# Two fused graph layers rebuilt on per-node scalars, with five split chunks in each

## What was changed

The vector-wide sums of the epilogues (squares, products with biases, the attention score) are replaced: TensorE gets extra matmul columns that deliver dot products per node, ScalarE sums squares with its accumulator, and VectorE works on 128x4 or 128x8 scalars. The arctanh is taken from two logarithms. Waits name the step that they need instead of the last one. The gated pass splits five chunks instead of four, with 5 half-chunk buffers instead of 4; the hyperbolic pass has 10 instead of 8. In the hyperbolic pass the stages move to other chunks. In the diff below, "..." stands for lines left out; removed helpers are in the listing above.

```diff
 HALVES = 2 * CHUNKS
-HALF_QT, HI_BUFS, GRU_HI_BUFS = QT // 2, 8, 4
-WHOLE_CHUNKS = {GRU: (0, 1, 2, 5), HYPER: (0, 1, 7)}
-GRU_SPLIT_AT = ((3,), (4,), (6,), (7,))
-GRU_LO_AT = ((3,), (4,), (6,), (7,))
+HALF_QT, HI_BUFS, GRU_HI_BUFS = QT // 2, 10, 5
+MLP_HI_BUFS = 8
+WHOLE_CHUNKS = {GRU: (0, 1, 7), HYPER: (0, 1, 7)}
+SIDES = 4
...
             def gru_embed(b):
                 pe.wait_ge(act_part, b * 2 + 2)
-                for k, o in ((W_EMBED, e[1]), (W_TOP, e[2])):
+                if not isinstance(b, int) or b > 0:
+                    pe.wait_ge(nodes_ready, b)
+                for k, o in ((W_EMBED, e[5]), (W_TOP, e[2])):
                     for q in range(QT):
                         s = slice(q * P, (q + 1) * P)
-                        last = mm(o[:, s], t[5][:, s], weight(k))
+                        mm(o[:, s], t[5][:, s], weight(k))
+                for q in range(QT):
+                    last = mm(e[3][:, q * SIDES:(q + 1) * SIDES], t[5][:, q * P:(q + 1) * P],
+                              side_w[:, 0:SIDES])
                 last.then_inc(mm_done, 1)
             def hyper_out(b):
                 pe.wait_ge(agg_copied, b + (BLOCKS + 1))
                 for q in range(QT):
+                    mm(e[1][:, q:q + 1], sqT[:, q * P:(q + 1) * P], ones[:, 0:1])
+                for q in range(QT):
+                    at = QT + 2 * q
+                    mm(e[1][:, at:at + 2], aggT[:, q * P:(q + 1) * P], side_w[:, SIDES:])
+                for q in range(QT):
                     s = slice(q * P, (q + 1) * P)
-                    mm(e[0][:, s], aggT[:, s], weight(W_BOT))
-                for q in range(QT):
-                    last = mm(e[1][:, q:q + 1], sqT[:, q * P:(q + 1) * P], ones[:, 0:1])
+                    last = mm(e[0][:, s], aggT[:, s], weight(W_BOT))
                 last.then_inc(mm_done, 1)
             def hyper_score(b):
                 pe.wait_ge(score_made, b + 1)
-                to_nodes(e[2], t[4], score_turned)
+                for q in range(QT):
+                    last = mm(e[2][:, q * P:(q + 1) * P],
+                              score[:, q:q + 1].to_broadcast([P, P]),
+                              ident[:, :])
+                last.then_inc(score_turned, 1)
...
@@ -425,7 +446,7 @@
                 return {0: first, 2: second, 4: third}
             slots = [{0: gru_msg, 1: gru_gates, 4: gru_turn, 6: gru_turn_back, 7: gru_embed},
-                     {1: hyper_out}, {}]
+                     {0: hyper_out}, {}]
             slots += [mlp_slots(r) for r in range(ROUNDS)]
@@ -443,7 +464,7 @@
                     run_slot(p, b - 1, c)
                 elif p:
                     run_slot(p - 1, BLOCKS - 1, c)
-                if p == HYPER and c == SCORE_SLOT and (not isinstance(b, int) or b > 1):
+                if p == HYPER and c == 4 and (not isinstance(b, int) or b > 1):
                     hyper_score(b - 2)
...
             def gru(b, lifting=None, splitting=True):
-                def round_at(place):
-                    for c in GRU_SPLIT_AT[place] if splitting else ():
+                def round_at(c):
+                    if splitting:
                         round_chunk(GRU, b + 1, c)
                 aggregated(GRU, b)
                 nc.scalar.activation(aggT[:, :], acc[:, b % 2, :], ACT.Copy).then_inc(agg_copied, 1)
-                lift_small(lifting, 1, ACT.Sqrt)
                 act.wait_ge(mm_done, mm_before(GRU, b) + 1)
                 nc.scalar.activation(t[0][:, :], e[0][:, :], ACT.Relu,
                                      bias=cols[:, C_MSG:C_MSG + 1]).then_inc(act_part, 1)
-                round_at(0)
-                lift_small(lifting, 2, ACT.Ln)
-                round_at(1)
-                lift_small(lifting, 3, ACT.Tanh)
+                round_at(2)
+                if lifting is not None:
+                    lift_angle(lifting)
+                round_at(3)
                 act.wait_ge(mm_done, mm_before(GRU, b) + 2)
                 for g in range(2):
                     last = nc.scalar.activation(t[1 + g][:, :], e[1 + g][:, :], ACT.Sigmoid,
                                                 bias=bias_rz[:, g:g + 1])
                 last.then_inc(gate_rz, 1)
+                round_at(4)
                 act.wait_ge(gate_lin, b + 1)
                 nc.scalar.activation(t[3][:, :], t[1][:, :], ACT.Tanh,
                                      bias=cols[:, C_IH + 2:C_IH + 3]).then_inc(gate_new, 1)
-                round_at(2)
-                round_at(3)
-                small(gru_norm_ask(b), ACT.Sqrt)
+                round_at(5)
+                norms(b)
+                round_at(6)
+                log_pair(b)
                 act.wait_ge(ln_out, b + 1)
                 nc.scalar.activation(x_gru[:, bass.ds(b * QT, QT), :].rearrange("p q f -> p (q f)"),
                                      t[4][:, :], ACT.Copy)
-                lift_small(lifting, 5, ACT.Ln)
                 act.wait_ge(mm_done, mm_before(GRU, b) + 4)
-                nc.scalar.activation(t[5][:, :], e[0][:, :], ACT.Copy).then_inc(act_part, 1)
+                nc.scalar.activation(t[5][:, :], e[1][:, :], ACT.Copy).then_inc(act_part, 1)
                 act.wait_ge(mm_done, mm_before(GRU, b) + 5)
-                nc.scalar.activation(lift[0], e[1][:, :], ACT.Copy).then_inc(w_copied, 1)
+                for q in range(QT):
+                    last = nc.scalar.activation(t[0][:, q * P:(q + 1) * P], e[5][:, q * P:(q + 1) * P],
+                                                ACT.Square, accum_out=y_sq[:, q:q + 1])
+                last.then_inc(y_squared, 1)
+                sides = side[:, bass.ds(b, 1), :, :].rearrange("p b k q -> p (b k) q")
+                nc.scalar.activation(sides, e[3][:, 0:QT * SIDES].rearrange("p (q k) -> p k q", q=QT),
+                                     ACT.Copy)
+                act.wait_ge(y_squared, b + 1)
+                nc.scalar.activation(y_root[:, :], y_sq[:, :], ACT.Sqrt).then_inc(y_root_ready, 1)
                 top = top_part[:, bass.ds(b * QT, QT), :].rearrange("p q f -> p (q f)")
                 nc.scalar.activation(top, e[2][:, :], ACT.Copy).then_inc(top_copied, 1)
...
+            def norms(b):
+                act.wait_ge(norms_asked, b + 1)
+                nc.scalar.activation(norm_out[:, :, :], norm_in[:, :, :],
+                                     ACT.Sqrt).then_inc(norms_ready, 1)
+            def log_pair(b):
+                act.wait_ge(clip_ready, b + 1)
+                nc.scalar.activation(logs[:, 0, :, :], clipped[:, :, :], ACT.Ln, bias=ones[:, 0:1])
+                nc.scalar.activation(logs[:, 1, :, :], clipped[:, :, :], ACT.Ln, bias=ones[:, 0:1],
+                                     scale=-1.0).then_inc(logs_ready, 1)
+            def lift_angle(b):
+                act.wait_ge(angle_asked, b + 1)
+                nc.scalar.activation(angle_out[:, :], angle_in[:, :],
+                                     ACT.Tanh).then_inc(angle_ready, 1)
+            def hyper_copy(b):
+                aggregated(HYPER, b)
+                nc.scalar.activation(aggT[:, :], acc[:, b % 2, :], ACT.Copy)
+                nc.scalar.activation(sqT[:, :], acc[:, b % 2, :],
+                                     ACT.Square).then_inc(agg_copied, 1)
+            def hyper_var(b):
+                act.wait_ge(var_asked, b + 1)
+                nc.scalar.activation(var_out[:, :], var_in[:, :], ACT.Sqrt).then_inc(var_ready, 1)
+            def hyper_near(b):
+                act.wait_ge(mm_done, mm_before(HYPER, b) + 1)
+                nc.scalar.activation(near_norm[:, :], e[1][:, 0:QT],
+                                     ACT.Sqrt).then_inc(near_rooted, 1)
+                act.wait_ge(near_rooted, b + 1)
+                nc.scalar.activation(near_tanh[:, :], near_norm[:, :],
+                                     ACT.Tanh).then_inc(near_ready, 1)
+            def hyper_squares(b):
+                act.wait_ge(y_made, b + 1)
+                for q in range(QT):
+                    s = slice(q * P, (q + 1) * P)
+                    last = nc.scalar.activation(t[1][:, s], t[0][:, s], ACT.Square,
+                                                accum_out=both_sq[:, 1, q:q + 1])
+                last.then_inc(both_squared, 1)
+                act.wait_ge(both_squared, b + 1)
+                act.wait_ge(sum_ready, b + 1)
+                nc.scalar.activation(both_root[:, :, :], both_sq[:, :, :],
+                                     ACT.Sqrt).then_inc(both_ready, 1)
+            def hyper_log(b):
+                act.wait_ge(hyper_clip_ready, b + 1)
+                clip = clipped[:, 0, :]
+                nc.scalar.activation(logs[:, 0, 0, :], clip, ACT.Ln, bias=ones[:, 0:1])
+                nc.scalar.activation(logs[:, 1, 0, :], clip, ACT.Ln, bias=ones[:, 0:1],
+                                     scale=-1.0).then_inc(hyper_logs_ready, 1)
+            def hyper_angle(b):
+                act.wait_ge(hyper_angle_asked, b + 1)
```

(271 more changed lines are left out.)

227 lines of the change are left out of this document (59 added, 168 removed).

## The program it belongs to

```python
# gated layer
agg = adj @ x
msg = relu(agg @ W_msg.T + b_msg)
x = layernorm(x + gru_cell(msg, x, W_ih, W_hh, b_ih, b_hh))
# hyperbolic layer; log_map_zero(y) = arctanh(clip(|y|)) * y / |y|, exp_map_zero(v) = tanh(|v|) * v / |v|
h = exp_map_zero(log_map_zero(x) @ embed)
h = h_add(h, embed_bias)          # Moebius addition: scalars from |h|^2, h.bias, |bias|^2
neigh = exp_map_zero(adj @ log_map_zero(h))
out = h_add(exp_map_zero(log_map_zero(concat(x, neigh)) @ layer), layer_bias)
x = layernorm(x + out)
# attention layer (score s = x @ H_v), then 5 aggregations with a three-layer perceptron each
```

## Where the time went without the edit

| | before |
|---|---|
| median time | 2042.0 us |
| profiled execution | 2038.43 us, span 2036.6 us |
| busy TensorE / VectorE / ScalarE | 91% / 87% / 66% |
| granted clock of TensorE, mean | 0.965 |
| VectorE, one `adj_lo` subtract (half a chunk) | 1217 ns |
| ScalarE, one `adj_hi` rounding (half a chunk) | 1050 ns |
| VectorE, one operation on 128x4 scalars | 162 ns |
| VectorE, one pass over 128x512 of `work` | 684 to 692 ns |
| ScalarE, one table load | 1283 ns |

### Its profile

How to read it: one execution, slowest core, us unless ns; L and a number is a source line. 1 busy time by engine, 2 the same in 40 slices (tenths; PEclk the granted TensorE clock), 3 DMA queues, 4 the chain that set the end, 5 groups by cost and what they waited for, 6 DMA issues and landing times.

```text
span 2036.6 us, 28359 instructions
## 1 busy us (share of the span) xinstructions
PE 1861.6 (91%) x9132; PEld 1454.5 (71%) x9132; DVE 1762.5 (87%) x2895; ACT 1351.1 (66%) x1497; POOL 0.8 (0%) x7
## 2 busy tenths in 40 slices
PE   7989988688881998989989999999999999999997
PEld 3545554455651998989877887888888887888885
DVE  1787887799998999999969998888888888899997
ACT  1645653555554887979867777777776677777774
POOL 0000000000000000000000000000000000000000
PEclk9999999798985999999999999999999999999999
DMA  9855565477770454545479999999999999999993
GB/s 394 312 208 188 203 227 186 179 255 249 262 251 2 166 186 150 203 156 197 168 254 345 344 337 346 344 339 344 343 342 341 343 347 344 343 344 345 354 355 119
DMA packets 75817, 545.63 MB, mean 268 GB/s; under 512 B 8544, under 2 KB 8544, under 8 KB 9824
## 3 DMA queue, kind: packets, MB, share of 16 engines
q1 hardware_dynamic: 75744, 544.58, 73.4%
HBM read 542.45 MB, written 2.10 MB: 267 GB/s over the span
## 4 chain that ended last, share of the span: by engine, by line
PE 55%; DVE 36%; issue 6%; ACT 1%; DVEq 1%; DMA 1%; SPq 0%
PE acc L350 48%; DVE ring L820 7%; DVE ring L1093 7%; PE epi L350 7%; DVE adj_lo L820 5%; DVE t L820 3%; DVE sc L820 2%; DVE sc L823 2%; DVE work L820 2%; DVE stats L831 1%; DMA ring<-in_adj 1%; DVE t L823 1%; DVE t L826 1%; DVE mv L834 0%; DVE work L823 0%
## 5 line engine op out<-in xcount | busy, mean ns | idle before, releaser
L820 DVE TENSOR_TENSOR adj_lo<-ring,adj_hi 128x1024 fp32r<-128x1024 f32 x766 | 887.7, 1217 | 105.5 <-ACT adj_hi L727 102.9
L727 ACT ACTIVATE adj_hi<-ring 128x1024 fp32r<-128x1024 f32 x766 | 756.8, 1050 | 95.5 <-PE acc L350 93.1
L350 PE MATMUL acc<-adj_hi,value_hi 128*128 128x512 f32 x1280 | 533.6, 417 | 6.3 <-DVE adj_lo L820 6.3
L350 PE MATMUL acc<-adj_hi,value_lo 128*128 128x512 f32 x1280 | 499.7, 390 | 0.0
L350 PE MATMUL acc<-adj_lo,value_hi 128*128 128x512 f32 x1280 | 499.6, 390 | 0.0
L350 PEld LDWEIGHTS acc<-adj_hi,value_hi 128*128 128x128 f32 x1280 | 240.6, 188 | 73.2 <-DVE adj_lo L820 15.5
L350 PEld LDWEIGHTS acc<-adj_lo,value_hi 128*128 128x128 f32 x1280 | 240.5, 188 | 65.8 <-issue 18.7
L350 PEld LDWEIGHTS acc<-adj_hi,value_lo 128*128 128x128 f32 x1280 | 240.3, 188 | 50.8
L601 ACT ACTIVATE s_out<-s_in 128x8 f32<-128x8 f32 x105 | 21.9, 209 | 202.6 <-DVE s_in L823 115.3
L518 PE MATMUL epi<-ident,ring 128*128 128x128 f32 x1024 | 136.1, 281 | 20.0 <-ACT ring L670 13.3
L670 ACT ACTIVATE ring<-ring,minus_max 128x2048 f32<-128x2048 f32 x64 | 128.3, 2005 | 32.9 <-DVE minus_max L823 32.8
(11 more groups left out here) (136 smaller groups left out, 1915.3 us busy)
## 6 DMA issues: line engine op xcount, KB each, us to landing
ring<-in_adj SPq DMA_DIRECT2D x448, 1024.0 KB, 4.8
ring<-in_adj_rows SPq DMA_DIRECT2D x64, 1024.0 KB, 5.0
xT<-in_x_feats SPq DMA_DIRECT2D x1, 2048.0 KB, 26.5
out<-x_gru SPq DMA_DIRECT2D x8, 256.0 KB, 5.3
x_in<-in_x_nodes SPq DMA_DIRECT2D x1, 1792.0 KB, 9.0
w<-in_weights SPq DMA_DIRECT2D x1, 1024.0 KB, 13.0
brow<-in_rows SPq DMA_DIRECT2D x1, 320.0 KB, 13.8
x_in<-in_x_nodes SPq DMA_DIRECT2D x1, 256.0 KB, 3.2
```

The source lines that it names most:

```text
L350: return nc.tensor.matmul(o, lhsT, rhs, start=start, stop=stop)
L727: nc.scalar.activation(adj_hi[hi_buffer(p, c, h)][:, :, :], ring[:, c, part, :], ACT.Copy).then_inc(hi_ready, 1)
L820: return v.tensor_tensor(o, a, b, op)
```

## Measured

The edit saved 3.6% of the run time.

The kernel after takes 1968.7 us (median; 1966.29 to 1970.33, 4 runs) against 2041.9 us before: a ratio of 0.964, with a 95% interval of 0.9626 to 0.9655.

A forecast was written before the change was run, and what follows sets the result against it. In the first two layers, the only part where weight changes, the chain was taken to run through VectorE more than TensorE. Savings of 13, 31 and some 18 us sum to 62 us, giving 1980 us, between 1950 and 2010.

The forecast's parts named there:

- All three of its terms: First two layers: savings of 13 us in the gated pass, 31 us in the hyperbolic pass and some 18 us in the tails.
- Hyperbolic pass, predicted 28.3 us a block and 31 us in all: Hyperbolic pass: block falls from 33.0 us to about 28.3 us, set by TensorE; 31 us over six and a half blocks.
- Gated pass, predicted 38.5 us a block and 13 us in all: Gated pass: block falls from 40.7 to 38.5 us with less VectorE work; 13 us over six blocks.
- a wait at chunk 6: Gated pass: chunk 6 is rounded behind the norm's square root; in the feared case it stalls TensorE longer than counted.
- a wait for the next aggregate's copy behind four squares and a root on ScalarE: Gated pass: four squares plus a root stand on ScalarE ahead of that copy; no separate size given.
- Tails of the two passes, predicted 18 us: Two tails, TensorE idle 18 and 24 us of 40: fewer handovers and shorter strings return some 18 us.
- can run a block ahead, so TensorE should set about 28.3 us: Hyperbolic pass: VectorE loses ten wide passes and, with ten buffers, leads by a block; TensorE needs 24.1 us plus about 4 us.
- The fifth split chunk and the extra columns: Gated pass, TensorE: a split chunk costs 2.76 us against 3.44 us whole; the added columns take about that back.
- The feared other side, a gated loop locked by new waits at 2055 us: Gated pass: chunk 6, embedding and message each stall TensorE 3 us more, clock falls, some 10 us a block; slower 0.06.

## Review

### Why the prediction was right

The main cause of the 73 us is the vector-wide work taken off VectorE: products, squares and sums over 128x512, 0.69 us each, that stood in program order ahead of what TensorE waits for: the subtracts in the hyperbolic pass, and in the gated pass mainly the tiles that TensorE transposes (22.1 of 25.2 us of waits). It is shown from both sides. In the old kernel, with ten such passes in each gated block and eight in each hyperbolic block cut to 8 of 128 features and nothing else touched, the time was 1975.7 us, 65 us less. In the new kernel, with as many passes put back, it was 2026.6 us, 58 us more. So the passes are worth about 60 us with either schedule, and all the rest of the change (shorter scalar strings, named waits, moved stages, buffers, the fifth split chunk, the work that replaces the passes) 7 us when the passes are narrowed (1975.7 to 1968.7) and 13 us when they stay (2039.8 to 2026.6). A narrowed pass still takes 0.18 to 0.19 us, so the 7 us hold what is left of them too.

The prediction was 1980 us, a sum of 62 us, with the right mechanism. All three of its terms came out larger than it said, so it was no luck of errors that cancel. Between the profiled executions, 69.4 us apart, the parts below add up to 69.8 us (34.9 + 18.6 + 20 - 3.7). The steps:

- **Hyperbolic pass, predicted 28.3 us a block and 31 us in all.** It takes 27.6 us, and the pass is 34.9 us shorter (233.3 to 198.4). TensorE sets it, as forecast: three whole chunks and five split ones (rounded by ScalarE, subtracted by VectorE) plus 3.6 us of slots for the epilogue, with no wait in the trace. Before, TensorE waited 24.9 us for subtracts in 190 us, and the longest wait cost more than itself: after 3.4 us of waiting (chunk at 466.70 us), 12 matmuls took 5.3 us instead of 2.8, at a granted clock of 0.50.
- **Gated pass, predicted 38.5 us a block and 13 us in all.** It takes 37.4 us a block, and six blocks brought 18.6 us ((317.03 - 74.21) - (302.06 - 77.86), from embedding to embedding). The estimate was 5.6 us too low over the six blocks. The prediction named a wait at chunk 6, which ScalarE now rounds behind the norm's root, and it is there, 2.1 us a block. It also named a wait for the next aggregate's copy behind four squares and a root on ScalarE; that one is only 0.2 us, since most of the string hides behind chunk 0. Not in the estimate was the clock: behind the wait at chunk 6 it fell in four of seven blocks and cost 1.6 us each time.
- **Tails of the two passes, predicted 18 us.** From 22 and 34 us to 13 and 23 us, 20 us. VectorE's work in them fell from 45 to 20 us.
- **Start.** Not in the sum. The first block's embedding came at 77.9 instead of 74.2 us, 3.7 us later; across all these runs it came anywhere from 74.2 to 80.9 us, so not all of that is the change's.
- **With ten buffers VectorE "can run a block ahead, so TensorE should set about 28.3 us".** True in its result, but the margin was taken to be wide and is nil. With eight buffers the new kernel took 1994.7 us; with every scalar step waiting for its own end it took 1995.3 us, although in both the wide passes stayed out. In the new kernel the loop of handovers, in which VectorE and ScalarE wait for each other in turn, takes 27.9 us, a little more than TensorE's 27.6 us, and what is added to it shows almost in full: 3.7 us of waiting in the scalar strings made the block 3.6 us longer, and 5.4 us of passes put back brought the loop from 27.9 to 33.2 us once the lead was used up.
- **The fifth split chunk and the extra columns.** The prediction had them cancel. A split chunk spares TensorE 0.68 us, the extra columns cost 0.8 us in the embedding (2.59 against 1.80 us). With four split chunks the new kernel took 1964.9 us instead of 1968.7, so the fifth gained nothing; that it cost 3.8 us is not clear of noise. In the profiled executions the wait at chunk 6 is 2.1 us with five and 1.6 us with four, and the clock fell behind it in four of seven blocks with five and in none with four. That the longer wait is what lets the clock fall is my reading; no run tested the wait alone.
- **The feared other side, a gated loop locked by new waits at 2055 us,** did not come: the new waits are 2.1 us at chunk 6 and 0.2 us at the message, together less than the 5 us a block that TensorE waited before (16.6 + 5.5 + 3.1 us in five blocks). The falling clock that it feared did come, but at 1.6 us in about half of the blocks.

Two of my expectations fell: that eight buffers instead of ten, or scalar steps that each wait for their own end, would cost the new kernel under 8 us. The parts do not add up: each of the two, the ten buffers and the waits that name an earlier step, costs 26 to 27 us when taken away alone, yet the old kernel with narrowed passes, which has neither, lies only 7 us behind. I read them as needs of the new stage order, in which the copy of the aggregate stands behind the roundings of the next block, and not as gains of their own. That is argued and not shown; a kernel with the old order and the new scalars was not run.

### What to carry to other kernels

Where an in-order engine feeds the bottleneck between strings of its own work, what counts is the work ahead of the feed, not its busy share: here 5.0 and 4.0 us a block, taken off the passes of the gated and the hyperbolic block in the old kernel, returned 4.5 and 4.0 us. When a rebuilt schedule makes the bottleneck run without a gap, look at once for the next loop of handovers and measure its slack by lengthening it; here it was nil in the hyperbolic pass, where additions of 3.7 and 5.4 us cost nearly their full length, but not in the gated pass, where 6.8 us put back cost 3.0 us a block. Undo every part of such a change by itself, since one of them (here the fifth split chunk) may gain nothing.

### What the runs showed of the hardware

- Scalar operations of VectorE on 128x4 elements overlap when none waits for the one before: starts 0.07 to 0.13 us apart at 0.16 us each, against 0.20 us and more with a wait. Over the strings of one hyperbolic block the added waits made 3.7 us. The Trainium skill, VectorE: DVE Perf Modes, section "The DRAIN you can't avoid", says that eight copies with a semaphore after each took as long as with one at the end, so that "the semaphore costs nothing extra here". For these small operations the trace differs, and the measurement decides.
- Two waits of the same length left TensorE's clock in different states. In both cases TensorE had run the 12 matmuls of a chunk about 0.23 us apart and then waited for a subtract. After 2.05 us (chunk at 182.24 us) the matmuls began 0.43 us apart and the chunk took 4.6 us; after 2.06 us (chunk at 220.28 us) they began 0.23 us apart and it took 3.0 us. The first matmul of each, and windows with the granted clock (the number after GpSimd's), 0.50 and 1.00:

```profile
182.24 0.80 PE L358 MATMUL acc<-adj_hi,x_hi 128*128 128x512 f32 x1 [2.05 <-DVE adj_lo L916]
220.28 0.50 PE L358 MATMUL acc<-adj_hi,x_hi 128*128 128x512 f32 x1 [2.06 <-DVE adj_lo L916]
```

```profile
182.30:185.40 3.10, 3.10 (x8) 2.43 (x9) 3.03 (x13) 1.00 (x2) 0.00 (x0) 0.50 0.67 283
220.30:223.10 2.80, 2.80 (x12) 2.28 (x13) 2.74 (x9) 0.91 (x1) 0.00 (x0) 1.00 0.75 316
```

That is why gated blocks of the new kernel take 36.5 us or 38.0 to 38.3 us. The Trainium skill, TensorE: Matmul & The Clock Gate, section "What's actually happening", gives the array two clock levels, 1.2 and 2.4 GHz; the two granted clocks agree with that, and so, nearly, do the two spacings. What decides between the two after equal waits, these runs do not show.
